# A ViT block on eight cores: norm weights applied at eviction, nested fc1, fc2 in column tiles, output by feature

### What does this kernel compute?

```python
h = tokens + pos_embed                              # (64, 197, 192)
h = h + poly_attention(layernorm(h))                # part a
x = layernorm(h)                                    # part b
nl = LN(x, g, b)                                    # g, b per set (large / small) and per norm
a_large = attn(nl, heads=12, channels=192)
a_small = sum(gum[i] * attn(ns, 12 // (i + 1), 192 // (i + 1)) for i in range(3))
x = x + attn_out
def mlp(xp, keep):                                  # cmask keeps the first `keep` features
    hid = gelu((xp * cmask) @ w1 + b1)              # 192 -> 768
    return (hid @ w2 + b2) * cmask                  # 768 -> 192
m_large = mlp(nl2, 192)
m_small = sum(gum[i] * mlp(ns2, 192 // (i + 1)) for i in range(3))   # keep = 192, 96, 64
out = h + x + mlp_out
```

### What was edited?

Norm gain and shift are applied by ScalarE when it evicts the transposed activations, once into z (full precision) and once into xT (rounded); the weights are prepared once, with no matmuls. The last pass has 128 rows. Features are reordered so that the small branches are nested: fc1 of a small pair adds block by block to one PSUM bank and the Gelu is read after each block. The three Gelu outputs are combined by VectorE ("mix"), and one set of fc2 weights serves all branches. fc2 writes features on the output partitions in 32-column tiles, after y has been carried into the same banks by identity matmuls ("res"), and the output is stored by feature. PSUM banks are given out singly, values are packed with a stride of 17 in place of 32, and the order is new.

```diff
-        def by_feature(dst, s, w, col, width):
-            ps = passes(width)
-            for j, (c, r0, r1, k) in enumerate(ps):
-                ins = tile_mm(dst, w[r0:r1, k, col:col + 128], xT[s][r0:r1, c, :], j == 0, j == len(ps) - 1)
+        PASSES = ((0, 0), (0, 1), (1, 0), (2, 2), (2, 3))
+        def by_feature(dst, s, w, col):
+            for j, (c, k) in enumerate(PASSES):
+                ins = tile_mm(dst, w[:, k, col:col + 128], xT[s][:, c, :], j == 0, j == len(PASSES) - 1)
...
+        def by_block(dst, s, w, col, n):
+            low, high = BLOCKS[n]          # BLOCKS = [(0, 96), (96, 128), (128, 192)], taken 2, 1, 0
+            if n == 2:
+                for j, k in enumerate((2, 3)):
+                    ins = nc.tensor.matmul(dst, w[:, k, col:col + 128], xT[s][:, 2, :], start=j == 0, stop=False, skip_group_check=True)
+                return ins
+            for j, (c, k) in enumerate(((0, 0), (0, 1), (1, 0))):
+                ins = nc.tensor.matmul(dst, w[low:high, k, col:col + 128], xT[s][low:high, c, :], start=False,
+                                       stop=n == 0 and j == 2, skip_group_check=True)
...
+        def outer_mm(step):                # fc2, one of six per pair
+            mixed = [hid_slot(p, n, m) if branches(p) == 3 else m for n in range(3)]
+            for j in range(4):
+                nc.tensor.matmul(psum[32 * j:32 * j + 32, t, 0:TP], w_fc2[:, m, 32 * j:32 * j + 32],
+                                 hid[:, mixed[0 if j < 3 else 1], :], start=False, stop=m == HC - 1, skip_group_check=True)
+            for j in range(4):
+                i, k = divmod(j, 2)
+                ins = nc.tensor.matmul(psum[32 * j:32 * j + 32, t + 1, 0:TI], w_fc2[:, m, 128 + 32 * k:160 + 32 * k],
+                                       hid[:, mixed[2], i * TI:(i + 1) * TI], start=False, stop=m == HC - 1, skip_group_check=True)
...
             if what == "fc2":
-                for u in range(2):
-                    tt = 2 * i + u
-                    for m in range(HC):
-                        ins = tile_mm(psum[0:T, place(t), u * D:u * D + width], hid[:, (br * HC + m) % HT_SLOTS, tt * T:(tt + 1) * T],
-                                      w_fc2[:, m, at:at + width], m == 0, m == HC - 1)
+                outer_mm(step).then_inc(sem["fc2_done"], 1)
+            if what == "res":
+                for tt in range(4):
+                    nc.tensor.matmul(psum[:, t, tt * T:(tt + 1) * T], yp[0:T, tt, 0:128], ident[0:T, 0:T],
+                                     start=tt == 0, stop=False, skip_group_check=True)
+                for u in range(2):
+                    for i in range(2):
+                        ins = nc.tensor.matmul(psum[64 * i:64 * i + 64, t + 1, u * T:(u + 1) * T], yp[0:T, 2 * i + u, 128:D],
+                                               ident[0:T, 0:T], start=u == 0, stop=False, skip_group_check=True)
...
             if what == "xT":               # ScalarE; gained(step): the two norms of part b
+                if gained(step):
+                    nc.scalar.activation(z[0:rows, n % 2, :], psum[0:rows, t, 0:TP], ACT.Identity, scale=gain, bias=shift)
+                    nc.scalar.activation(xT[s][0:rows, c, :], psum[0:rows, t, 0:TP], ACT.Identity, scale=gain, bias=shift)
...
+            if what == "mix":              # VectorE
+                nc.vector.tensor_scalar(part[0], part[0], gum[:, 0:1], None, ALU.mult)
+                nc.vector.scalar_tensor_tensor(part[1], part[1], gum[:, 1:2], part[0], ALU.mult, ALU.add)
+                nc.vector.scalar_tensor_tensor(part[2], part[2], gum[:, 2:3], part[1], ALU.mult, ALU.add)
...
-        def setup_tensor(pe, step):        # bias matmuls of in_b, out_b, const_a, const_b, fc1, fc2: all gone
-                for m in range(HC):
-                    at = bank[:, 4 * m:4 * m + 3]
-                    mm(at, raw(HID, 0)[:, m * 128:(m + 1) * 128], kept_shift[:, 0, :], start=True, stop=False)
-                    last = mm(at, rest(HID)[:, m * 128:(m + 1) * 128], kept_shift[0:64, 1, :], start=False, stop=True)
```

More of the change, by code:

```diff
@@ L60, in project_out, with inner, outer @@
     return [(p, x, "back", t) for t in range(4)] + transposes(p, x, 1) + [(p, x, "proj", 0), (p, x, "proj", 1)]
+def inner(p, n, ms):
+    return [(p, "b", "fc1", 6 * n + m) for m in ms]
 def mlp(p):
[L65 to L70, removed]
+    def outer(m):
+        return [(p, "b", "fc2", m)]
+    start = [(p, "b", "res", 0)]
+    if branches(p) == 1:
+        return (inner(p, 0, (0, 1)) + start + inner(p, 0, (2,)) + outer(0) + inner(p, 0, (3,)) + outer(1) + inner(p, 0, (4,))
+                + outer(2) + inner(p, 0, (5,)) + outer(3) + outer(4) + outer(5))
+    one, two = (0, 1, 2), (3, 4, 5)
+    steps = inner(p, 2, one) + inner(p, 1, one) + inner(p, 0, one) + [(p, "b", "mix", m) for m in one] + start
+    for m in one:
+        steps += outer(m) + inner(p, 2, (m + 3,))
+    return steps + inner(p, 1, two) + inner(p, 0, two) + [(p, "b", "mix", m) for m in two] + outer(3) + outer(4) + outer(5)
 def stages(p):
@@ L95, in work_of, with fc1_order, hid_slot, hid_holders @@
     return (p, x, use[what]) if what in use and x in "ab" else None
-def last_fc2(p):
-    return (p, "b", "fc2", 2 * branches(p) - 1)
+def fc1_order(p):
+    return [step for step in mlp(p) if step[2] == "fc1"]
+def hid_slot(p, n, m):
+    return n * 3 + m % 3 if branches(p) == 3 else m
+def hid_holders():
+    found, held = {}, {}
+    for p in range(PAIRS):
+        for step in fc1_order(p):
+            k = hid_slot(p, step[3] // 6, step[3] % 6)
+            if k in held:
+                found[step] = held[k]
+            held[k] = (p, "b", "fc2", step[3] % 6)
+    return found
+HID_BEFORE = hid_holders()
 def needs(step, groups, uses):
@@ L106, in needs @@
     found = []
-    again = max(k for k in range(p) if first_of_set(k)) if p else None
     if x == "l":
[L110 to L114, removed]
         return found
     if x == "w":
-        if p and what in ("in_b", "out_b", "fc1", "fc2"):
-            found.append({"in_b": (p - 1, "b", "v", 1), "out_b": (p - 1, "b", "proj", 1)}.get(what, last_fc2(p - 1)))
-        return found
+        return []
     if what == "img" and 2 * p + n >= IMG_SLOTS:
@@ L143, in needs @@
         found.append((p - 1, x, "back", 3))
[L144 to L149, removed]
+    if what == "fc1" and step in HID_BEFORE:
+        found.append(HID_BEFORE[step])
+    if (what, n) == ("v", 0) and p:
+        found.append((p - 1, x, "pv", 5))
+    if what == "out" and p:
+        found.append((p - 1, "b", "out", 0))
+    if (x, what, n) == ("b", "xT", 0):
+        found.append((0, "w", "affine", 0))
+    if step == (0, "a", "score", 0):
+        found.append((0, "w", "out_a", 0))
+    task = {("qk", 0): f"in_{x}", ("proj", 0): "out_a" if x == "a" else f"out_{SET_OF[p]}", ("residual", 0): "const_a",
+            ("const", 0): "mask", ("out", 0): "mask"}.get((what, n))
     if task:
-        found.append((of, "w", task, 0))
+        found.append((0, "w", task, 0))
+    if what == "fc1":
+        found += [(0, "w", task, 0) for task in ("in_a", "in_b", "out_a", "out_s", "out_l", "fc1", "fc2", "tok")]
     use = work_of(step)
@@ L160, in needs @@
             if what == "xT":
[L161 removed]
+                found.append([(q, z, "v", 1), (q, z, "proj", 1), fc1_order(q)[-1]][m])
     return found
[L165 removed]
 SCORE_STEPS = ("score", "max")
[L167 to L170 removed]
+SINGLE_STEPS = ("tok", "xT", "qk", "v", "back", "proj", "mrow")
@@ L172, in in_turn, with shares_bank_of @@
+PREPARE = ("tok", "in_a", "const_a", "affine", "out_a", "in_b", "out_l", "mask", "out_s", "fc1", "fc2")
+LOADS = ("tok", "in_a", "const_a", "affine", "out_a", "in_b", "out_b", "mask", "fc1", "fc2")
+def shares_bank_of(step):
     p, x, what, n = step
+    if x in "lw":
+        return None
+    if what == "ot":
+        return (p, x, "pv", 2 * n)
+    if what == "pv" and n % 2 == 1:
+        return (p, x, "pv", n - 1)
+    if what == "fc1" and branches(p) == 3 and n < 12:
+        return (p, x, "fc1", 12 + n % 6)
+    if what in ("fc2", "out"):
+        return (p, x, "res", 0)
+    return None
@@ new lines, in bank_width, with keeps_bank, frees_bank @@
+def bank_width(step):
+    p, x, what, n = step
+    if x in "lw":
+        return 0
+    if what in SCORE_STEPS or what == "res":
+        return 2
+    if what in SINGLE_STEPS or (what == "pv" and n % 2 == 0) or what == "fc1":
+        return 1
+    return 0
+def keeps_bank(step):
+    p, x, what, n = step
+    return x in "ab" and (what == "res" or (what == "pv" and n % 2 == 0) or (what == "fc1" and branches(p) == 3 and n >= 12))
+def frees_bank(step):
+    p, x, what, n = step
+    return x in "ab" and (what in ("ot", "out") or (what == "fc1" and branches(p) == 3 and n < 6))
@@ L173, in in_turn, with loads_of, load_signal, signals @@
+def loads_of(task):
+    return {"tok": 2, "in_a": 1, "const_a": 1, "affine": 1, "out_a": 1, "in_b": 3, "mask": 4, "out_b": 1, "fc1": 2,
```

(135 more changed lines are left out.)

645 lines of the change are left out of this document (272 added, 373 removed).

### What did one profiled run look like?

How to read it: one execution, slowest core, us unless ns; L and a number is a source line. 1 busy time by engine, 2 the same in 40 slices (tenths; PEclk the granted TensorE clock), 3 DMA queues, 4 the chain that set the end, 5 groups by cost and what they waited for, 6 DMA issues and landing times.

```text
span 468.7 us, 7479 instructions; the slowest of 8 cores (419.2 to 468.7 us)
## 1 busy us (share of the span) xinstructions
PE 431.4 (92%) x2940; PEld 329.2 (70%) x2940; DVE 196.8 (42%) x496; ACT 157.0 (33%) x248; POOL 67.5 (14%) x54
## 2 busy tenths in 40 slices
PE   4999999897999998899999999999999988997886
PEld 3897586665776666778868866778877666675756
DVE  4566235477631238643431245545210547501410
ACT  1011521462135463131575242341434201256040
POOL 6011000260015000300020032301013003000120
PEclk9989556999555599689999655999955555569799
DMA  7546603316050052000014010330021050000000
GB/s 194 158 119 183 193 1 71 86 36 177 2 139 18 1 141 69 0 1 1 3 35 125 14 30 1 75 82 2 3 92 54 16 141 1 2 1 14 1 13 27
DMA packets 12302, 27.20 MB, mean 58 GB/s; under 512 B 3734, under 2 KB 5996, under 8 KB 12268
## 3 DMA queue, kind: packets, MB, share of 16 engines
q1 hardware_dynamic: 12268, 26.73, 21.7%
HBM read 10.82 MB, written 1.21 MB: 26 GB/s over the span
## 4 chain that ended last, share of the span: by engine, by line
PE 83%; DVE 9%; ACT 3%; issue 3%; DMA 2%; SPq 0%; ACTq 0%
PE psum L700 70%; DVE neg_max L1093 4%; PE psum L834 4%; PE psum L883 2%; ACT probs L942 2%; DMA img<-in_x 2%; DVE xn L1110 1%; PE psum L605 1%; PE psum L604 1%; DVE xT L1079 1%; DVE rden_b L1108 1%; PE psum L580 1%; ACT xT L914 1%; PE psum L888 1%; PE psum L579 0%
## 5 line engine op out<-in xcount | busy, mean ns | idle before, releaser
L942 ACT ACTIVATE probs<-psum 99x792 f32<-99x792 f32 x96 | 74.9, 831 | 52.8 <-PE psum L700 52.6
L700 PE MATMUL psum<-w_fc,hid 128*99 128x192 f32 (+2 forms) x384 | 60.7, 327 | 1.5 <-ACT hid L964 0.8
L700 PEld LDWEIGHTS psum<-w_fc,hid 128*99 128x99 f32 x384 | 56.9, 199 | 4.2 <-issue 3.0
L700 PE MATMUL psum<-xT,w_fc 128*128 128x396 f32 (+2 forms) x192 | 53.6, 408 | 1.7 <-DVE xT L1079 1.5
L1093 DVE TENSOR_REDUCE neg_max<-psum 99x4 f32<-99x788 f32 x48 | 44.8, 973 | 21.1 <-PE psum L700 20.8
L964 ACT ACTIVATE hid<-psum,bias_fc 128x396 f32<-128x396 f32 x48 | 27.7, 591 | 58.2 <-PE psum L700 57.7
L700 PEld LDWEIGHTS psum<-xT,w_fc 128*128 128x128 f32 (+2 forms) x192 | 36.0, 207 | 15.2 <-issue 14.1
L914 ACT ACTIVATE xT<-psum 128x396 fp32r<-128x396 f32 (+1 forms) x40 | 18.6, 495 | 79.6 <-PE psum L834 79.5
L700 PE MATMUL psum<-w_tok,img 128*99 128x192 f32 x192 | 41.3, 378 | 3.6 <-DMA img<-in_x 3.6
L977 POOL TENSOR_TENSOR rstd_b<-ve_b,neg_half 99x8 f32<-99x8 f32 (+1 forms) x8 | 10.7, 1336 | 228.1 <-DVE ve_b L1061 228.1
L700 PEld LDWEIGHTS psum<-w_tok,img 128*99 128x99 f32 x192 | 36.3, 197 | 7.5 <-DMA img<-in_x 4.7
(11 more groups left out here) (138 smaller groups left out, 549.1 us busy)
## 6 DMA issues: line engine op xcount, KB each, us to landing
img<-in_x SPq DMA_DIRECT2D x16, 297.0 KB, 4.2
q_st_a<-qk_hi_a SPq DMA_DIRECT2D x16, 148.5 KB, 2.8
k_st_a<-qk_hi_a SPq DMA_DIRECT2D x16, 148.5 KB, 3.1
q_st_b<-qk_hi_b SPq DMA_DIRECT2D x16, 148.5 KB, 2.9
k_st_b<-qk_hi_b SPq DMA_DIRECT2D x16, 148.5 KB, 3.1
hid<-in_w_fc SPq DMA_DIRECT2D x2, 768.0 KB, 4.9
q_st_a<-qk_lo_a SPq DMA_DIRECT2D x8, 148.5 KB, 3.0
k_st_a<-qk_lo_a SPq DMA_DIRECT2D x8, 148.5 KB, 3.0
```

The lines of the kernel that those rows point to most:

```text
L700: return nc.tensor.matmul(dst, lhs, rhs, start=first, stop=last)
L942: nc.scalar.activation(probs[:, 2 * (w % 2) + n % 2, :, :], psum[0:T, 2 * t:2 * t + 2, 0:TP], func, bias=bias)\
```

### What were the times without the change?

| what | value |
|---|---|
| timed runs | 442.65 us median of 3 (436.41 to 460.06) |
| profiled execution, span of its slowest core | 468.7 us (cores from 419.2; own time not recorded apart from the span) |
| granted TensorE clock, that core / lowest and highest of the others | 0.774 / 0.855 and 0.898 |
| TensorE matmul busy | 431.4 us (92%), 2940 records |
| VectorE busy | 196.8 us (42%) |
| ScalarE busy | 157.0 us (33%) |
| GpSimd busy | 67.5 us (14%) |
| chain that ended last | TensorE 83%, VectorE 9%, ScalarE 3%, issue 3%, DMA 2% |

### What did the forecast say?

TensorE was taken as the bound; savings of 33 (setup), 10 (fc1), 14 (fc2) and 7 us (full rows) sum to 64, of which about 45 were expected, giving 396 us, 372 to 424 in 8 of 10 cases.

### Faster or slower?

Faster: a run takes 28.8% less time than it did.

The changed kernel took 313.28 us (median of 4 runs, 311.95 to 313.54) against 442.31 us (436.41 to 460.06): a ratio of 0.7122, 95% interval 0.7029 to 0.7215.

The account below looks back on a forecast made before the run.

Parts of the forecast that it names:

- full rows may give back 60 to 80 ns on 112 passes, 7 us: Last pass of each group: 64 rows take 418 ns against 340 for 128 rows, so filling them saves 7 us.
- the clock: TensorE's granted clock: in the opposing case, the denser stream spends 40 us more at the lower level, about 20 us lost.
- I expect about 45 of: Whole kernel: about 45 us of the 64 us of priced TensorE savings become time, since waits hidden now will show.
- the sum of 64 us: TensorE busy time saved: 33 us setup matmuls, 10 fc1, 14 fc2 and 7 full rows in the last passes.
- The new waits I named: Small pairs' fc1 waits for each Gelu before adding the next block; VectorE gets 36 combining operations; opposing case: about 1 us in 24 places.
- net 14 less: fc2: 60.7 us becomes 37 (34 to 51 by width cost), plus about 10 for carrying in y by identity matmuls.
- fc1, 10 us: fc1: 192 records fall to 156 because nested blocks need 48 passes instead of 66 per small pair, saving 10 us.
- setup, 33 us of rows: Matmuls folding norm weights into w_in, w_out and w_fc1: 112 records removed, about 33 us.
- about 445 us: Opposing case: fc2 price proportional to width, Gelu turns exposed, about 20 us lost to low clock; no chance of its own.
- The front end did stay: Start of the kernel, bound by the image loads: claimed to stay as it was; no size given.

### Why was the prediction wrong?

The change made the kernel faster by 129 us (442.3 to 313.3 us, ratio 0.7122, interval 0.7029 to 0.7215), where 46 us were forecast with a range that ended at 372 us. **The largest single cause is the last pass of every five-pass group, which went from 64 rows to 128.** Made alone in the kernel before, this edit took it from 436 us (as timed again beside it) to 397.8 us (ratio 0.9117, interval 0.9049 to 0.9185); undone alone in the changed kernel, it took 313.3 us to 358.7 us. The other parts that were isolated: leaving out 80 of the 112 setup matmul records brought 11 us alone and 18 us on top of the 128-row pass (397.8 to 379.9 us), and giving out PSUM banks singly was worth 27 us (340.2 us with the old scheme put back).

- **Missed: "full rows may give back 60 to 80 ns on 112 passes, 7 us".** This is the step that failed most. It compared mean durations of records (418 and 340 ns). A projection of twenty matmuls in four groups takes 3.23 us with a 64-row pass in each group and 2.00 us without, at full clock, so each such pass costs 0.26 (by the starts) to 0.3 us, and 112 of them 30 to 34 us even at full clock. Less than half of the cost stands in the record of the narrow pass; it stands whole in the starts: from start to start, 192-column matmuls follow each other in 88 ns at equal row counts, in 180 ns when the rows go from 128 to 64, and in 257 ns when they go back (396 columns: 180, 269 and 371 ns). The rows of the page before could have shown it: for the projection of part b, 64 full-row records for 12.9 us and 16 narrow ones for 6.7 is 202 against 419 ns of busy time per record, and 0.2 us more on each of 112 records is already 24 us.
- **Missed: the clock.** The prediction took the clock as a cost: a denser stream might lower it and lose 20 us. It rose, from 0.86 on the mean of the cores to 0.96. Taking span times (1 - clock) as what it costs, that is about 56 us before (429 us at 0.87, the outlying core left out) and 12 us after (309 us at 0.96), so up to 44 of the 129 us, spread over the causes above. With the 64-row pass put back alone in the changed kernel the mean clock was 0.89. Four of its cores then ran 48 us at 1.2 GHz in one stretch, 97% busy by the records of one of them; the changed kernel was back at 2.4 GHz after 7 to 10 us. Which matmuls of that stretch hold the clock down was not isolated. In the kernel before the clock also fell just behind the setup matmuls of one column each, on all eight cores, and on three cores right behind those of three columns, though TensorE was busy for 3.40 of 3.40 us; with these matmuls left out both falls were gone, but other falls came or stayed and the mean clock only went to 0.874. The Trainium skill, page "TensorE: Matmul & The Clock Gate", Part 1, says that the gate follows how busy the PE has been. With the profile's busy share put for "busy" the runs do not bear that out: the share was 92% before and 91% after while the clock rose, it was 97% all through that stretch of 48 us, and 100% ahead of the fall behind the three-column matmuls.
- **Missed: "I expect about 45 of" the sum of 64 us, as hidden waits would show.** In the kernel before waits did grow: with a 128-row pass and without setup matmuls, TensorE's idle time grew from 40 to 50 us. In the changed kernel it was 26 us, at the same clock. The single banks did about half of that: with the old banks put back in the changed kernel, idle was 39.7 us, against 28.1 at the same clock with single ones. The other half is shown by no single run; it is the waits of TensorE for xT and xn, 15 us with both edits on the kernel before, which are 3 us in the changed kernel even with the old banks. The prediction gave the banks and the order no term at all. The new waits I named did not appear among the long ones; neither the combining nor a Gelu is among the waits of the changed kernel's TensorE that are longer than 0.2 us in total.
- **Held: fc2, "net 14 less".** 53.5 us of group rows became 39.7, with y carried in at 6.5 of the 10 us allowed. The price of a 396-column record (108 ns, 20.8 us over 192) lay between the two bounds given, 89 and 178; that of the 198-column one (65 ns, 12.4 us over 192) lay below the 89, so the tiles' 33.2 us came out just under the lower bound of 34. That the tiles are 32 columns wide adds almost nothing: one tile of 128 took 20.9 us in place of 20.8.
- **Held, a little high: fc1, 10 us.** With the 128-row pass in both, 42.9 us became 35.9, 7 us for 36 passes fewer.
- **Held in size: setup, 33 us of rows.** On core 7 of the kernel before (419.2 us) they were 27.1 us (four more small records included). The 80 that were left out are 17.5 of these, and they were worth 11 us of time alone and 18 with the 128-row pass.
- **A sum that does not come out: the way to "about 445 us".** By the terms given it is 442 - 64 + 14 + 24 + 20 = 436, or 454 when added to the forecast. None of its three parts came.

What the runs isolated is 57 (128-row pass and most of the setup, together) + 27 (banks) = 84 us. By rows alone, fc1 and fc2 give 21 and the rest of the setup 9. That is 114 us, a rough sum, as rows are not time and the edits need not add. About 10 to 15 us are left; the order of work, the part of the clock that goes with it, and the output by feature were not tried one by one.

The front end did stay: TensorE waited 5.8 us for the images, 3.4 before.

### What carries over to other kernels?

Before adding up durations, look at the same group of matmuls as a whole (records per us in the timeline) and divide by its count: a cost that sits between the starts of records shows there and not in their mean duration. A pass that uses half the rows is not cheaper than a full one if its neighbours use all of them; filling its rows, even with a negligible product, made this kernel 9% faster with one edit. And when TensorE is the bound, price banks and clock too: the banks were worth 27 us here, and up to 44 us came with the granted clock.

### What did the runs show of the hardware?

A change of the row count between neighbouring matmuls costs about 0.09 us on the way from 128 rows to 64 and 0.17 to 0.19 us on the way back at 2.4 GHz (the start-to-start steps given above). A change of the output width can cost as well: in the changed kernel, with 128 rows and 396 moving columns throughout, the step from fc1's 128-column tile to fc2's 32-column tile took 266 to 274 ns in place of 180. At 1.2 GHz twenty records took 5.34 us with four 64-row passes (core 4 of the changed kernel with these put back) and 3.62 us with full rows (core 0 of the kernel before with the 128-row pass), so 0.43 us per pass:

```profile
96.79 5.34 PE L616 MATMUL psum<-w_out_a,xT 128*99 128x192 f32 x20
```

```profile
311.37 3.62 PE L700 MATMUL psum<-w_out_b,xT 128*99 128x192 f32 x20 [1.65 <-DVE xT L1079]
```

The Trainium skill, page "TensorE: Matmul & The Clock Gate", Part 3, says that weight loads overlap running matmuls only when the row groups differ. Here they overlap when they are the same: twenty full-row pairs of load and matmul took 2.00 us, each load starting about 85 ns ahead of its matmul while the one before still ran, and at the change of rows the load started only 2 ns ahead. Part 2 of the same page also lets a load go ahead into the background weight buffer, and that agrees with the full-row stream.

How long the granted clock stays at 1.2 GHz after a fall depended on the matmuls: 7 to 10 us in the changed kernel, 27 to 48 us at the same place of the work when each group had a 64-row pass, though the records showed TensorE busy 97% of the time (core 0).
